# A fused four-layer transformer kernel: order of the rope picks, gate scaling of Wo, x halves by tile, and identity matmuls in the attention front

**Profile.** One profiled execution on the slowest core, in us unless ns is written; L12 is line 12 of the kernel. 1 busy time (PEld: TensorE's weight loads), 2 busy tenths in 40 slices (PEclk: granted clock), 3 DMA queues, 4 the chain that ended last, 5 costly groups with the idle time before them and its releaser, 6 DMA issues. The chain is left out here.

```text
span 728.1 us, 12956 instructions; the slowest of 8 cores (719.6 to 728.1 us)
## 1 busy us (share of the span) xinstructions
PE 663.4 (91%) x4394; PEld 517.8 (71%) x4394; DVE 457.8 (63%) x1123; ACT 409.3 (56%) x808; POOL 314.1 (43%) x317
## 2 busy tenths in 40 slices
PE   4789999999996999879999969998889999999998
PEld 3677787778764768746666558787777787777667
DVE  5876687668754245568777233456747866787660
ACT  5638667676654236426665712253766676666542
POOL 5546776777630076040120010004557768766500
PEclk9989999999997999968999969999999999999999
DMA  6724111111103159102330053300131111111000
GB/s 128 202 45 132 32 35 44 28 27 42 46 1 92 39 90 232 61 12 26 45 37 1 1 102 106 115 3 2 38 134 37 46 35 24 35 47 35 12 2 15
DMA packets 22192, 39.84 MB, mean 55 GB/s; under 512 B 4912, under 2 KB 18032, under 8 KB 21360
## 3 DMA queue, kind: packets, MB, share of 16 engines
q1 hardware_dynamic: 22128, 39.01, 23.0%
HBM read 21.81 MB, written 0.26 MB: 30 GB/s over the span
## 5 line engine op out<-in xcount | busy, mean ns | idle before, releaser
L793 POOL TENSOR_TENSOR L_attn_sums<-L_attn_sums,L_attn_probs 128x512 f32<-128x512 f32 (+1 forms) x154 | 197.6, 1283 | 84.5 <-ACT L_attn_probs L1151 78.1
L1151 ACT ACTIVATE L_attn_probs<-L_attn_ps_s,bias 128x512 f32<-128x512 f32 (+1 forms) x208 | 139.8, 686 | 101.4 <-PE L_attn_ps_s L998 97.8
L1011 PE MATMUL L_attn_ps_u<-L_attn_probs,L_attn_v_sb 128*64 128x256 f32 (+1 forms) x832 | 100.4, 385 | 0.0
L1258 DVE CUSTOM_DVE_ANT_0 L_attn_unread<-L_attn_ps_x,Bw 128x402 f32<-128x402 f32 x126 | 72.6, 576 | 22.1 <-PE L_attn_ps_x L970 18.7
L1258 DVE CUSTOM_DVE_ANT_0 Bw<-L_attn_ps_x,Bw 128x402 f32<-128x402 f32 x126 | 72.2, 573 | 13.7 <-PE L_attn_ps_x L970 10.0
L1011 PEld LDWEIGHTS L_attn_ps_u<-L_attn_probs,L_attn_v_sb 128*64 128x64 f32 (+1 forms) x832 | 55.4, 136 | 31.5 <-issue 4.7
L1728 ACT ACTIVATE L_cross_probsT<-L_cross_ps_st 128x512 f32<-128x512 f32 (+1 forms) x104 | 57.3, 597 | 31.8 <-PE L_cross_ps_st L1539 31.0
L1630 DVE TENSOR_REDUCE L_cross_part<-L_cross_ps_s 128x1 f32<-128x804 f32 x64 | 61.1, 991 | 12.4 <-PE L_cross_ps_s L1526 11.7
L997 PE MATMUL L_attn_ps_s<-L_attn_qx,L_attn_kx 128*128 128x256 f32 (+1 forms) x208 | 57.0, 300 | 4.6 <-ACT L_attn_qo L1140 3.4
L997 PE MATMUL L_attn_ps_s<-L_attn_qx,keys 128*128 128x256 f32 (+1 forms) x208 | 56.5, 295 | 3.7 <-ACT L_attn_qo L1140 3.0
L970 PE MATMUL L_attn_ps_x<-L_attn_kx,L_attn_qx 128*128 128x402 f32 x128 | 49.4, 386 | 5.6 <-issue 2.6
(11 more groups left out here) (355 smaller groups left out, 1418.0 us busy)
## 6 DMA issues: line engine op xcount, KB each, us to landing
keys<-keys SPq DMA_DIRECT2D x64, 100.5 KB, 2.2
L_attn_kx<-L_attn_ko SPq DMA_DIRECT2D x64, 100.5 KB, 2.2
W<-in_L_mlp_w SPq DMA_DIRECT2D x4, 1024.0 KB, 8.1
Bw<-in_L_w_wo SPq DMA_DIRECT2D x2, 1024.0 KB, 10.7
keys<-W SPq DMA_DIRECT2D x16, 100.5 KB, 3.2
keys<-cross_k_lo SPq DMA_DIRECT2D x16, 100.5 KB, 3.8
A<-in_L_w_wq SPq DMA_DIRECT2D x2, 768.0 KB, 11.2
ctx_rows<-in_ctx SPq DMA_DIRECT2D x1, 832.0 KB, 6.2
```

The costliest lines, as they stand in the source:

```text
L793: eng.tensor_tensor(total, total, tile, ALU.add).then_inc(added_up, 1)
L1011: ins = pe.matmul(ps_u[own(h), 0:Q], v_sb[j // 2 % 2][0:w, k, head:head + width], probs[0:w, (KT * j + k) % RING, h * Q:(h + 1) * Q], star ...
L1151: act.activation(probs[0:w, n % RING, :], ps_s[n % 2][0:w, :], ACT.Exp, bias=bias[0:w, k:k + 1]).then_inc(exped, 1)
L1258: dve.tensor_tensor_reduce(out=unread[n % 2][:, 0:w], in0=rate_bank(n)[:, 0:w], in1=mask_row[:, c:c + w], scale=-1.0, scalar=BIG, op0=ALU. ...
```

**Timings so far.**

| | before |
|---|---|
| median of 3 runs (lowest to highest), us | 728.08 (727.35 to 755.5) |
| time of the profiled execution, us | 729.93 |
| its span, slowest core (cores: lowest to highest), us | 728.1 (719.6 to 728.1) |
| granted TensorE clock, mean of the slowest core | 0.960 |
| busy: TensorE / VectorE / ScalarE / GpSimd | 91% / 63% / 56% / 43% |
| granted clock from 0 to 31.84 us (front of L0's attention) | 1.00 |
| granted clock from 31.84 to 72 us (its pairs 0 and 1) | 0.92 |
| granted clock from 493 to 515 us (front of L3's attention) | 0.92 |
| TensorE busy of these three stretches, us | 19.98 of 31.84, 34.33 of 40.16, 17.38 of 22.00 |

**Computes.**

```python
x = L0(x, ctx, mask)         # cross attention with 16 heads of 64, then an MLP
x = L1(x, ctx, ...)          # rope self attention, cross attention, two gated MLPs chosen by a mask
x = L2(x, ctx)               # memory gate
x = L3(x, ctx, mask)         # as L0, other weights
# L0 and L3; x is [256, 256] on a core, ctx is [1601, 128]:
qn = layernorm(x, ln_q_g, ln_q_b)
q = qn @ Wq * 64 ** -0.5;  k, v = split(ctx @ Wkv)
attn = softmax(where(mask, q @ k.T, -big));  out = attn @ v      # per head
x = x + tanh(attn_gate) * (out @ Wo)
x = x + tanh(ff_gate) * (gelu(layernorm(x) @ W1) @ W2)
# L1 needs cos and sin rows picked by position ids, and vm, a mask by token types
```

**Change tried.** Six edits, all in the attention function:

- The rope picks move from tile 3 of pair 0 to tile 7, their copy to tile 8, and they take their place in the order of uses of the PSUM bank `ps_m` instead of writing into `ps_u`.
- The scaling of `Wo` by its gate, one ScalarE instruction at tile 9 of pair 0, becomes one instruction per pair, each on that pair's 256 columns.
- The first half-tile of `x_hi` is made by ScalarE straight from PSUM, and `x_hi` and `x_lo` are made by row tile.
- In the first attention only: 10 identity matmuls ahead of the transposes and 2 behind them, and 4 behind each of the first two key chunks.
- In both attentions: 4 identity matmuls ahead of the turning of the maxima of pair 0 and 5 behind it.
- The wait for all values moves ahead of them; a query product waits for both halves.

```diff
-    MASKS_AT, PICKS_AT = 1, 3
+    MASKS_AT, PICKS_AT, ROPE_AT = 1, 7, 8
...
+            if first and j == 0 and k == PICKS_AT:
+                m_order.append(("picks", 0))
...
-                    idle=None if first else (ps_m, (6, 4)))
-        masks = ExpertMasks(ph, st, io, (u_raw, u_sb, inv_rows), sums[1], ps_u) if first else None
+                    idle=(ps_m, (10, 2) if first else (6, 4)))
+        masks = ExpertMasks(ph, st, io, (u_raw, u_sb, inv_rows), sums[1], ps_m) if first else None
...
+                    elif kind == "picks":
+                        pe.wait_ge(masks.rope_taken, 1)
...
-                if k == 0 and j == 0 and masks:
-                    pe.wait_ge(masks.rope_taken, 1)
...
             def output(j):
-                if j == 0:
-                    pe.wait_ge(wo_ready, 1)
+                pe.wait_ge(wo_ready, j + 1)
...
-                    pe.wait_ge(x_ready, 1)
+                    pe.wait_ge(x_ready, 2)
                     make_q(0)
                 if first:
                     pe.wait_ge(ctx_ready[chunk], 1)
                     make_k(0, chunk)
+                    if chunk < 2:
+                        keep_busy(pe, st, ps_m, 4)
...
+            pe.wait_ge(v_taken, V_PARTS)
+            keep_busy(pe, st, ps_s[1], 4)
             pe.wait_ge(consts_ready, 2 * HG)
             turn_tops(0)
+            keep_busy(pe, st, ps_s[1], 5)
...
                     if masks and j == 0 and k == PICKS_AT:
+                        take_m(("picks", 0))
                         masks.tensor(pe)
...
             norm.first_tile(act)
+            for f in range(2):
+                act.activation(x_hi[:, f, 0:P], ps_s[0][:, f * P:(f + 1) * P], ACT.Identity, scale=norm.gain[:, f:f + 1],
+                               bias=norm.shift[:, f:f + 1]).then_inc(x_hi_ready, 1)
             norm.wait(act)
-            act.activation(x_hi[:, :, :], st.XT[:, :, :], ACT.Copy).then_inc(x_hi_ready, 1)
+            act.activation(x_hi[:, :, P:2 * P], st.XT[:, :, P:2 * P], ACT.Copy).then_inc(x_hi_ready, 1)
...
-                    if k == GATE_WO_AT and j == 0:
-                        act.wait_ge(st.gates_ready, 1)
-                        act.wait_ge(st.wo_loaded[n], 16)
+                    if k == GATE_WO_AT:
+                        if j == 0:
+                            act.wait_ge(st.gates_ready, 1)
+                            act.wait_ge(st.wo_loaded[n], 16)
                         g = 2 * (n == "L3")
-                        act.activation(st.Wo, st.Wo, ACT.Copy, scale=st.gates[:, 1, g:g + 1]).then_inc(wo_ready, 1)
+                        part = st.Wo[:, j * D:(j + 1) * D]
+                        act.activation(part, part, ACT.Copy, scale=st.gates[:, 1, g:g + 1]).then_inc(wo_ready, 1)
...
-            dve.wait_ge(x_hi_ready, 1)
-            dve.tensor_tensor(x_lo[:, :, :], st.XT[:, :, :], x_hi[:, :, :].bitcast(F32), ALU.subtract).then_inc(x_ready, 1)
+            norm.wait(dve)
+            for t in range(2):
+                dve.wait_ge(x_hi_ready, t + 2)
+                cols = slice(t * P, (t + 1) * P)
+                dve.tensor_tensor(x_lo[:, :, cols], st.XT[:, :, cols], x_hi[:, :, cols].bitcast(F32), ALU.subtract).then_inc(x_ready, 1)
...
-                    if masks and j == 0 and k == PICKS_AT:
+                    if masks and j == 0 and k == ROPE_AT:
                         masks.take_rope(dve)
```

More of the change, by code:

```diff
@@ L1043, in finish_last_pair @@
                 pe.wait_ge(u_taken, NJ)
+                pe.wait_ge(wo_ready, NJ)
                 for qt in range(2):
```

**Effect.** The kernel now needs 2.0% more time.

| | before | after |
|---|---|---|
| median, us (lowest to highest, 6 runs each) | 728.32 (727.35 to 755.5) | 742.58 (739.96 to 756.13) |
| ratio, 95% interval | | 1.0197 [1.0144, 1.025] |
| time of the profiled execution, us | 729.93 | 739.96 |
| its span, slowest core, us | 728.1 | 738.1 |
| TensorE busy, mean granted clock (slowest core) | 91%, 0.960 | 93%, 0.925 |

The measured 742.58 us can only be read with the granted clocks beside it: in each of these six runs of the changed kernel at least one pair of neighbouring cores had a mean granted clock of 0.93 or less, 11 of the 24 pairs in all, and the slowest core was one of them.

What follows compares the result with a forecast made beforehand. TensorE was taken as held by waits in the program order of pair 0 and the two fronts, not by its own work. 2.7 + 1.2 + 0.5 + 0.4 + 0.6 = 5.4 us off 728.1 gave 722.7 us, range 718.5 to 727.

Steps and rivals of the forecast that it cites:

- the sum itself: Whole kernel: gains of 2.7, 1.2, 0.5, 0.4 and 0.6 us, together 5.4 us, taken off 728.1 us.
- The rival that was named: Identity matmuls obstruct TensorE's work and denser work lowers later pairs' clock: about 735 us; slower by over 2% had 0.02.
- Picks: Pair 0 of L0: rope picks moved to tile 7 let the third rating start 4.1 us earlier, 2.7 us left.
- Identity matmuls in L0's front: L0's front: identity matmuls may bring TensorE's faster pace earlier, counted as 0.6 us gained.
- Gate: Pair 0: ScalarE's 1.99 us instruction in pieces shortens TensorE's wait for the values copy, 1.2 us in L0, 0.5 in L3.
- Halves of x: L3's front: splitting by tile takes 0.4 us off the query product's 0.85 us wait for x_lo; little in L0.

Runs made afterwards that it cites:

- the third measurement of the change: The whole change, with no further edit, against the kernel before, on another chip: 724.41 us beside 728.84 us, ratio 0.995.

**Why the prediction missed, and where it was right.**

**The measured outcome.** The forecast was 722.7 us (718.5 to 727); the measurement was 742.58 us, 1.0197 of before. Its cause is the granted clock of a pair of cores in L3's attention: in the profiled execution cores 0 and 1 stood at 0.81 from 503 to 664 us, which lies between the two levels of 1.2 and 2.4 GHz, and did 1029 matmuls where an undisturbed core did 1135 (15.0 us of that stretch), while the six other cores ended at 717.4 to 723.2 us. The step that failed is the sum itself: it took waits off the slowest core's 728.1 us and left that core's mean clock of 0.960 as it was, where 0.925 was measured. The rival that was named, identity matmuls that are in the way and denser TensorE work that lowers the clock in the pairs of heads behind, at about 735 us, came nearest, but it had no chance of its own (735 us is within 2% of 728.1), and the runs do not bear out the identity matmuls as the cause.

**Is the lower clock the change's doing?** Not by itself. Repeated on two chips beside the kernel before, the whole change met such a pair of cores in 1 of 12 runs, the kernel before in 3 of 24, and the ratios were 0.9946 [0.9923, 0.9968] and 0.995 [0.9931, 0.997]: without those runs the medians went from 729.91 to 725.67 us and from 728.74 to 724.41 us, 4.2 and 4.3 us faster. The identity matmuls alone had it in 3 of 10 runs, the halves alone in 3 of 11, the change without identity matmuls in 2 of 10. Why the first six runs all met it, when of the six runs of the kernel before up to then only one (755.5 us) was above 730 us, stays open; that the change meets the lower clock more readily on some chips or at some times is not excluded, and whether the two cores of a pair must be in step for it was not tried.
**Where the clock is not lowered, the size of the forecast was nearly right by luck (5.4 us forecast, 4.2 and 4.3 us measured): its terms were not.** Take the start of the second head pair's scores (pair 1) as the mark, as a mean over the eight cores, in the profiled executions of before and of the third measurement of the change. L0 reaches it at 58.41 and 59.28 us (58.8 and 59.0 us in two other executions of the change; the cores of one execution lie up to 7 us apart), so L0 shows no gain where 4.5 us (2.7 + 1.2 + 0.6) had been promised. L3 takes 42.1 and 38.7 us from its transposes to the mark, so L3 gains 3.4 us where 0.9 us (0.5 + 0.4) had been.

- *Picks, 2.7 us forecast.* That TensorE would next wait for VectorE's maxima behind the mask chain was right. What failed is the end of that chain, which was taken unchanged from the kernel before: the third rating was to start 4.1 us earlier and started 0.2 us earlier in the mean (41.20 to 41.00 us), 2.3 us earlier on the core that had been read (44.38 to 42.13 us). The chain ended 2.0 us later (38.25 to 40.25 us): it began 1.2 us later, as did all of pair 0, and took 6.2 instead of 5.4 us, for a reason that was not tested. The size was also read from one core, which waited 3.80 us; over the cores the wait ran from 0.62 to 3.80 us, mean 2.31 us, and was long where VectorE itself had waited for the DMA of the rope table, which the change leaves as it was. In the changed kernel the wait at the third rating has a mean of 3.23 us (2.9 and 3.0 us in the two other executions): it moved and got no shorter. With the identity matmuls left out of the change it was 2.31 us, and L0 reached the mark at 57.18 us, 1.2 us earlier than before, in one execution.
- *Identity matmuls in L0's front, a gain of 0.6 us forecast, for which no row had been given.* They cost: in the third measurement the identity lands at 4.7 to 5.3 us, ten products are 20 passes of some 0.21 us, and the transposes start at 9.3 us in the mean instead of 6.2 us. The front wins most of that back, and pair 0 starts at 32.2 us instead of 31.0 us, 1.2 us late. This is clear of the spread: pair 0 starts at 32.2 to 32.4 us in the five traces with these matmuls and at 30.9 to 31.3 us in the four without. This price could have been read ahead: identity passes at a slow pace, in program order ahead of work whose input was ready.
- *Gate, 1.2 us in L0 and 0.5 us in L3.* The piece took 0.50 us where an eighth of 1.99 us had been taken, but the wait behind it is gone, as forecast. In L3 it was worth 1.5 us: with the halves alone pair 0 took 22.2 to 22.3 us on seven cores, and the change without identity matmuls, which differs within that pair only by the gate, took 20.7 to 20.9 us on the five cores without an unnamed wait. In the mean pair 0 of L3 shrank by 2.7 us, from 23.4 us (510.6 to 534.0) to 20.7 us (510.3 to 531.0). The rest of that, 1.2 us, is not the gate: four cores of before waited 2.2 to 2.9 us for a late DMA copy of keys and took 23.1 to 26.3 us, three of them with a lower granted clock behind it, and one core with the gate in pieces did so too (24.45 us). The two slowest cores of before (728.1 and 727.4 us) are among the four, so a good part of the gain in the metric hangs on these copies; why they were not late in the change's later runs was not tested. The identity matmuls around the turned maxima have no share in it: without them pair 0 took 20.75 us.
- *Halves of x, 0.4 us in L3.* The wait for x_lo fell by 0.25 us (0.85 to 0.60 us). Alone the halves brought 1.25 us from the transposes to the first scores (18.64 to 17.39 us) and a ratio of 0.997 [0.9943, 0.9998]. Most of this is clock: behind the longer wait five cores of before had a granted clock of 0.91 in this stretch and took 19.2 us, the three others 1.00 and 17.7 us. Without the halves the clock fell there on 7 of 16 cores in two executions, with them on none of 48 in six. With the whole change 0.7 us is left (17.97 us), as the identity matmuls around the turned maxima stand in the way: without them it was 17.55 us.

**What to carry to other kernels.**

Read a wait on every core before it is priced: here the row that carried the sum was 3.80 us on one core, 0.62 us on another and 2.31 us in the mean, and a wait on a busy engine that is moved down the program turns up at the next thing that engine must deliver. Ask what that engine waited for in its turn: here it was the DMA of a table, which no edit of the change touched. Matmuls that only keep TensorE busy belong where nothing that is ready stands behind them; ahead of the transposes they cost 3.1 us and were only partly repaid. With eight cores the slowest decides, so look at the cores' granted clocks before explaining a slowdown, and repeat it beside the old kernel: 2% slower at first became 0.5% faster in two repeats.

**What the runs showed of the hardware.**

The granted clock has a third value beside 1.00 and 0.50: 0.81, in the one trace that fell into it on two neighbouring cores together. There it came and went on both cores within half a microsecond, by their own spans (near 503 and 664.6 us). The runs without a trace give only mean clocks: every version of the kernel except the one with only four runs had some with a pair of cores under 0.945, the kernel before included (6 of 49 runs). Both cores of a pair were always low together, in 12 of the 23 such runs all four of a die; with pairs alone the time was 736 to 744 us, with a whole die 743 to 803 us. A stretch of L3's attention with TensorE busy nearly all the time lost 9.3% of its matmuls at 0.81, about half of the 19% by which the clock was lower; that work paced by the other engines makes the difference is likely, but was not tested.

The landing time of one DMA copy can set what a core does: copies of keys that landed in 2.2 us in most cores and executions took 5.2 to 5.9 us on four cores of the kernel before, issued just ahead of two 1024 KB loads, and TensorE waited 2.2 to 2.9 us for them.
